# Low parts of the output weights at the front of attention, low parts of the attention on VectorE, and one side product a tile later

## What was changed

The nine low parts of the router and output weights (woT), which GpSimd took one by one between tiles from tile 8 on, come ahead of its first attention work. The low part of each finished attention unit moves from GpSimd to VectorE, and from four to six tiles behind the unit's last tile. The q side of group 1 and the two v sides behind it come one tile later, and so do the first maxima of group 1.

```diff
-    SIDE_AT = {0: 4, 3: 5, 4: 6, 5: 7, 7: 8, 8: 9, 10: 10, PER_GROUP + 8: 11}
+    SIDE_AT = {0: 4, 4: 5, 5: 6, 6: 7, 7: 8, 8: 9, 10: 10, PER_GROUP + 8: 11}
...
-    for n, count in enumerate((3, 3, 2, 0, 2, 2, 2, 1, 1, 1, 1, 1, 1, 1, 1, 1, 2) + (1,) * (PER_GROUP * (GROUPS - 2) - 5)):
+    for n, count in enumerate((3, 3, 2, 0, 0, 2, 3, 2, 1, 1, 1, 1, 1, 1, 1, 1, 2) + (1,) * (PER_GROUP * (GROUPS - 2) - 5)):
...
-    SHARE_AT, HIGH_AT, LOW_AT, TURN_AT, PARTS_AT = LAG + 1, LAG + 1, LAG + 1, LAG + 5, LAG + 5
+    SHARE_AT, HIGH_AT, LOW_AT, TURN_AT, PARTS_AT = LAG + 1, LAG + 1, LAG + 3, LAG + 5, LAG + 5
...
     def run_pool(pool, redo=False):
-        def att_low(u):
-            pool.wait_ge(att_hi_set, u + 1)
-            G.tensor_tensor(att_lo[u % 2][:, :, :], att[u % 2][:, :, :], att_hi[u % 2][:, :, :], ALU.subtract).then_inc(att_lo_set, 1)
...
-                yield G.tensor_tensor(lo[:, row, at], raw[:, row, at], hi[:, row, at], ALU.subtract).then_inc(late_split, 1)
+                G.tensor_tensor(lo[:, row, at], raw[:, row, at], hi[:, row, at], ALU.subtract).then_inc(late_split, 1)
...
-        LATE_FROM = 8
         REST_AT = {0: 3, 2: 4}
-        late = low_parts()
+        low_parts()
         peaks(0)
         side_remainder(2)
...
-            for u in units_at(t, LOW_AT):
-                att_low(u)
-            if t >= LATE_FROM and not units_at(t, LOW_AT):
-                next(late, None)
-        for _ in late:
-            pass
...
     def run_dve(dve, redo=False):
+        def att_low(u):
+            dve.wait_ge(att_hi_set, u + 1)
+            V.tensor_tensor(att_lo[u % 2][:, :, :], att[u % 2][:, :, :], att_hi[u % 2][:, :, :], ALU.subtract).then_inc(att_lo_set, 1)
...
             for u in units_at(t, SHARE_AT):
                 normalize(u)
+            for u in units_at(t, LOW_AT):
+                att_low(u)
```

More of the change, by code:

```diff
@@ L2032, in run_dve @@
                 parts(u)
-        def att_low(u):
-            dve.wait_ge(att_hi_set, u + 1)
-            V.tensor_tensor(att_lo[u % 2][:, :, :], att[u % 2][:, :, :], att_hi[u % 2][:, :, :], ALU.subtract).then_inc(att_lo_set, 1)
         def last_parts():
```

## What the kernel has to compute

```python
def reference(x, cond, ...):
    hs = gru_scan(x, h0=cond, W, W_b, U, U_b)            # 1024 steps, width 256
    q, k, v = hs_pos @ Wq.T, hs_pos @ Wk.T, hs_tok @ Wv.T  # 16 query heads, 4 key/value groups, head 64
    q = rotate_pairs(q, q_phase_angle)
    att = q @ k.T / 8 + exp(alibi_log_slopes) * (pos_q - pos_k)
    att = softmax(where(causal, att, -inf))
    x = x + (att @ v).reshape(T, 1024) @ Wo.T
    f = haar_gated(x, sigmoid(silu(cond @ W1.T + b1) @ W2.T + b2))
    top2 = softmax(top_k(f @ Wg.T + bg, 2))              # 8 experts of rank 64
    return x + sum(top2 * 2 * gelu(f @ W1e.T) @ W2e.T)
```

## Where the time went without the edit

| | |
|---|---|
| median of 3 runs | 254.94 us (254.63 to 256.43) |
| the profiled execution's own time | 255.12 us |
| its span on the slowest core | 253.3 us (cores 251.5 to 253.3) |
| busy in the span | PE 215.9, DVE 178.6, ACT 174.4, POOL 111.6 us |
| chain that ended last | PE 26%, ACT 15%, POOL 8%, issue 6%, DVE 5% |
| granted TensorE clock | 0.99 to 1.00 on all cores |

### One profiled run, no edit

The page is one execution under the profiler, slowest core; times in us unless marked ns, Lnnn a source line. Parts: engine busy times, 40 slices in busy tenths (PEclk is TensorE's granted clock), DMA queues, the critical chain, the costliest instruction groups (busy, mean ns, idle before and its releaser), DMA issues.

```text
span 253.3 us, 7240 instructions; the slowest of 8 cores (251.5 to 253.3 us)
## 1 busy us (share of the span) xinstructions
PE 215.9 (85%) x2805; PEld 150.2 (59%) x2805; DVE 178.6 (70%) x552; ACT 174.4 (69%) x452; POOL 111.6 (44%) x197
## 2 busy tenths in 40 slices
PE   0097899999898999998888889798988898999992
PEld 0034566565565887677767766445564465668872
DVE  4548976877767899997677776653988575772671
ACT  4556786886687778644536993865996878796550
POOL 3434000003432000486544554074669999989120
PEclk9999999999999999999999999999999999999999
DMA  5689700000000000000000000110011010000001
GB/s 115 182 260 297 214 1 3 0 3 1 0 5 0 3 0 3 1 3 3 3 3 1 3 3 3 43 23 1 21 44 23 1 23 3 4 0 3 3 4 52
DMA packets 8542, 8.56 MB, mean 34 GB/s; under 512 B 2486, under 2 KB 6774, under 8 KB 8502
## 3 DMA queue, kind: packets, MB, share of 16 engines
q1 hardware_dynamic: 7664, 7.25, 10.5%
q10 hardware_dynamic: 838, 0.79, 1.1%
HBM read 6.73 MB, written 0.26 MB: 28 GB/s over the span
## 4 chain that ended last, share of the span: by engine, by line
PE 26%; ACT 15%; POOL 8%; issue 6%; DVE 5%; DVEq 0%; POOLq 0%; ACTq 0%
PE gru_bank L1290 7%; POOL probs_lo L1835 5%; ACT k_a L679 4%; PE gru_bank L1493 3%; ACT off L791 3%; POOL woT_lo L1799 2%; PE att_bank L2237 2%; PE att_bank L2211 2%; PE att_bank L2186 2%; PE att_bank L2292 1%; ACT probs L1909 1%; ACT probs_hi L1910 1%; PE att_bank L2187 1%; PE att_bank L2158 1%; PE att_bank L2355 1%
## 5 line engine op out<-in xcount | busy, mean ns | idle before, releaser
L1835 POOL TENSOR_TENSOR probs_lo<-probs,probs_hi 128x512 f16<-128x512 f32 (+3 forms) x48 | 43.9, 933 | 6.8 <-ACT probs_hi L1910 6.2
L1979 DVE TENSOR_REDUCE peak<-att_bank 128x1 f32<-128x512 f32 (+3 forms) x48 | 25.7, 555 | 17.1 <-PE att_bank L2161 9.8
L1909 ACT ACTIVATE probs<-att_bank 128x512 f32<-128x512 f32 (+3 forms) x48 | 23.9, 499 | 9.1 <-PE att_bank L2189 8.7
L1910 ACT ACTIVATE probs_hi<-att_bank 128x512 f16<-128x512 f32 (+3 forms) x48 | 24.0, 501 | 0.0
L791 ACT ACTIVATE off<-gru_bank 128x128 f16<-128x128 f32 x32 | 8.9, 278 | 20.6 <-PE gru_bank L1493 17.8
L1242 PE MATMUL gru_bank<-xT_hi,w_hi 128*128 128x512 f16 x24 | 8.7, 522 | 12.3 <-ACT w_hi L645 12.3
L2186 PE MATMUL att_bank<-q_a,k_a 97*128 97x512 f16 (+3 forms) x48 | 15.8, 329 | 2.5 <-ACT probs_hi L1910 1.7
L1109 DVE SCALAR_TENSOR_TENSOR off_rh<-gru_bank,by_r 128x128 f16<-128x128 f32 x32 | 9.3, 291 | 11.8 <-PE gru_bank L1290 11.8
L2158 PE MATMUL att_bank<-k_a,q_a 67*128 67x512 f16 (+3 forms) x48 | 15.3, 330 | 2.2 <-DVE peak L1979 1.2
L2187 PE MATMUL att_bank<-q_b,k_b 128*128 128x512 f16 (+3 forms) x48 | 15.7, 326 | 0.0
L1290 PE MATMUL gru_bank<-off,w_hi 128*128 128x64 f16 x128 | 9.3, 195 | 5.6 <-ACT off L791 3.0
(11 more groups left out here) (359 smaller groups left out, 765.7 us busy)
## 6 DMA issues: line engine op xcount, KB each, us to landing
xT<-in_xT SPq DMA_DIRECT2D x2, 512.0 KB, 6.8
wo_raw<-in_woT SPq DMA_DIRECT2D x2, 512.0 KB, 7.8
w_raw<-in_W ACTq DMA_DIRECT2D x1, 512.0 KB, 9.2
w_raw<-in_W SPq DMA_DIRECT2D x1, 512.0 KB, 4.7
wq_raw<-in_wqT SPq DMA_DIRECT2D x1, 512.0 KB, 6.4
w_raw<-in_w1T SPq DMA_DIRECT2D x1, 512.0 KB, 8.2
w_raw<-in_w2T SPq DMA_DIRECT2D x1, 512.0 KB, 10.8
k_b<-k_a SPq DMA_DIRECT2D x4, 128.0 KB, 2.4
```

Source lines behind the costliest of these rows:

```text
L1835: G.tensor_tensor(tile_view(probs_lo[r], t), tile_view(probs[r], t), tile_view(probs_hi[r], t), ALU.subtract).then_inc(probs_split, 1)
L1909: A(tile_view(probs[r], t), tile, ACT.Exp, scale=SCORE_SCALE)
L1910: A(tile_view(probs_hi[r], t), tile, ACT.Exp, scale=SCORE_SCALE).then_inc(probs_set, 1)
L1979: V.tensor_reduce(peak[:, c, g, qb:qb + 1], m_bank[turns.index(("max", i)) % 2][:, 0:max_width(i)], AX.X, ALU.max).then_inc(peak_done, 1)
```

## Measured

New time over old: 1.0034, so close to no change.

| | before | after |
|---|---|---|
| median | 254.92 us (21 runs, 254.49 to 256.43) | 255.89 us (21 runs, 253.92 to 265.56) |
| ratio | | 1.0034, 95% interval 1.002 to 1.0047 |
| span of the slowest core in the profile | 253.3 us | 254.2 us |
| median of the cores, per die | 252.3 and 252.8 us | 252.5 and 252.5 us |
| granted TensorE clock, mean by core | 0.992 to 1.000 | 0.991 to 1.000 |

The change made the kernel about 0.9 us slower, where 251.5 us had been forecast. The run at 265.56 us, in which all four cores of one die had a mean clock of 0.85 to 0.86, is left out of the ratio.

A forecast was written before the change was run, and what follows sets the result against it. The prediction took GpSimd's queue to bound attention between 190 and 220 us. From 254.9 us it took 2.7 for TensorE's idle and 0.7 for the later q side, giving 251.5 us, range 249.2 to 254.0.

The forecast's parts named there:

- GpSimd's queue sets the pace there: Attention, 190 to 220 us: GpSimd, busy 9.26, 9.84 and 9.40 us of ten, was taken as the limit.
- The woT parts fit into 6.90 us of waiting at the front and should cost nothing.: Front of attention: eight output-weight low parts, some 5.3 us, fit where GpSimd waited 6.90 us for the first peak.
- The att_lo cost VectorE 0.43 us each, 3.0 us where 1.9 to 3.7 of ten are free, and stand two tiles before their reader.: Attention: seven low parts of finished units, some 4.7 us on GpSimd, add 3.0 us to VectorE, which has room.
- The later q side keeps 0.7 us.: Second half's first exponentials: 1.21 us of ScalarE copies no longer precede them; about 1 us kept at most, 0.7 counted.
- The strongest way to a loss that I named: Attention: seven moved low parts and bunched maxima lengthen VectorE's queue, giving back 3 us and more: 255.5 us; no own chance.
- the 1.0 us with which it reached 255.5: Group-1 maxima one tile later in attention: "a bit more" loss beyond the 3 us given back, reaching 255.5 us.
- Two thirds of TensorE's idle, 2.7 us.: Attention, 190 to 220 us: relieving GpSimd recovers two thirds of TensorE's 3.9 us idle, 2.7 us.
- That ScalarE would be the next limit: Attention: once GpSimd is faster, ScalarE's exponentials, together with TensorE's row of products, set the pace; no separate size.

## Looking back

### Why the prediction was wrong

**The outcome and its cause.** The forecast was 251.5 us, 3.4 us faster; the kernel became 0.9 us slower, 254.92 to 255.89 us (ratio 1.0034, interval 1.002 to 1.0047), which is within 1%. The change consists of three pieces whose worth cancels on a core whose TensorE clock stays up: the output weights' low parts at the front gain 1.43 us, the attention's low parts on VectorE lose 0.58, the later q side loses 0.87. With all three such a core needs 86.02 us from its first instruction of attention to its first high part of the expert mixture, against 86.01 before. What makes the median slower is a fourth thing: TensorE's granted clock falls to 0.50 for some 3.4 us on some cores, near 195 us, in both kernels. Before the change this cost nothing, since GpSimd's queue set the pace there (86.02 us); after it, it costs 1.2 us (87.23). The slowest of eight cores gives the time, and in 16 of 20 runs of the changed kernel it was such a core. With 1.2 us taken off the spans of these cores, an estimate, the slowest span is 253.12 us on average instead of 254.00, and 32 runs of the kernel before have 253.15. With filler matmuls in TensorE's idle places the fall was gone from all 88 core spans, and all profiled cores stood at 86.00 to 86.08 us; the timed ratio of that kernel, 1.0012 with an interval of 0.9986 to 1.0039, points the same way but doesn't prove it by itself.

**"GpSimd's queue sets the pace there", for 190 to 220 us, because it was busy 9.26, 9.84 and 9.40 us of ten.** Right for the tiles 16 to 24, wrong from there to tile 47. With both moves of low parts, and with the front move alone, tiles 16 to 20 took 4.24 instead of 5.26 us, and with the front move alone tiles 20 to 24 took 5.87 instead of 6.27. But tiles 24 to 47, about 207 to 234 us, took 26.76 us in each of the kernels, within 0.02, with and without the attention's low parts on GpSimd, whose busy time there fell from 25.06 to 23.05 us. An engine that is busy 94% of a stretch there had just enough room.

**"The woT parts fit into 6.90 us of waiting at the front and should cost nothing."** Right. They took 5.2 us, from 157.2 to 162.5 us on the slowest core, and GpSimd still waited 1.41 us for the first maximum. Taken alone, with the fillers, this move brought the kernel before to a ratio of 0.9951 (0.9937 to 0.9965), the best of all that was run.

**"The att_lo cost VectorE 0.43 us each, 3.0 us where 1.9 to 3.7 of ten are free, and stand two tiles before their reader."** The sum put this at nothing, and the step failed. VectorE works in program order, and the two low parts of q (1.41 us) stand ahead of one att_lo, so TensorE waited 0.65 us for it where it turns the unit; with att_lo left on GpSimd it did not wait there. Nor is 0.43 us the price of each. In the kernel with both moves of low parts and the fillers, three of the seven, ahead of which GpSimd was idle, took 0.41 or 0.42 us; one that was still running when GpSimd's subtractions paused took 0.65, and the three others, beside such subtractions, took 0.80, 0.83 and 1.38: 4.9 us in sum. By an estimate, 0.80 less 0.41, some 0.4 of the 0.65 us of waiting are this price and the rest is the place in the queue. My 0.43 came from an operation that reads att_bank, not one that reads two tiles of SBUF; it took 0.43 although GpSimd was subtracting beside it. The Trainium skill, page "GPSIMD Engine Reference", section "1. Specifications", says that GpSimd shares its SBUF interfaces with VectorE, with contention for VectorE's instructions with two SBUF inputs; these durations agree. The whole move costs 0.58 us: 84.57 us without it, 85.15 with it. It loses 0.8 by tile 24 and gains 0.2 behind the last tile, where GpSimd's last remainders no longer stand behind an att_lo.

**"The later q side keeps 0.7 us."** The sign was wrong: 0.87 us lost. The first half was right, the exponentials of tile 4 start 1.1 us earlier. But the maxima that had been spread over tiles 4 to 7 now came as two, three and two in tiles 5 to 7, and the third of tile 6 waits for a bank that VectorE frees only behind the low parts of q. The v side and the scores of tile 7 stand behind it on TensorE, and tile 7 starts 0.92 us late. With this piece alone the kernel took 256.31 us, ratio 1.0058 (1.0038 to 1.0078). The strongest way to a loss that I named, VectorE's queue with 0.43 us for each of seven att_lo and the maxima a little more, pointed at the right engine. It had 3 us where 0.58 and 0.87 were measured, and the 1.0 us with which it reached 255.5 stood on no row; that the median came near 255.5 is luck.

**"Two thirds of TensorE's idle, 2.7 us."** This is the term that failed most: both low-part moves gave 0.85 us, the better one alone 1.43. Of the 3.9 us that TensorE was idle in the three windows, the trace of before puts 1.6 down to GpSimd's remainders, 1.0 to VectorE's maxima and 0.7 to ScalarE's exponentials; the prediction took a share of the whole without asking what each wait was for. That ScalarE would be the next limit was right: with the front move it was busy 4.24 us of 4.24 from tile 16 to tile 20. The arithmetic is off a little too: two thirds of 3.9 are 2.6, and the rows give 5.4 and 4.9 us for the two kinds of work where 5.3 and 4.7 were written.

**What no step of it had.** I read a clock of 1.00 on the profiled core and left the clock out. Three other cores of the same profile had 0.992. The fall was there to be seen, and that it cost nothing was a property of GpSimd's queue, which the change took away.

Left open: why the median of the kernel with the later q side alone rose by about 1.4 us, where the traces show 0.87 up to the experts' mixture and the mean of the core spans 1.04. Open is also why the changed kernel with fillers has a slowest span of 253.54 us on average, over 11 runs, and not the 253.12 of the estimate. The front move was not run without fillers.

### What to carry to other kernels

Price an engine's relief by the wait that ends last at each tile, not by its busy share: here 94% busy was no limit from tile 24 to tile 47, and 97% was one from tile 16 to tile 20. Before work moves to another in-order engine, look at what stands ahead of it in that queue and at who reads beside it, and when a group of operations is moved, see what stands behind it in program order. And if slack hides a disturbance that strikes some cores, such as a fall of the clock, taking the slack away brings the disturbance into the time of the slowest core; remove its cause together with the slack.

### What the runs showed of the hardware

- A two-input subtraction of 128x256 float32 and float16 tiles in SBUF took 0.41 to 0.43 us on VectorE where GpSimd was idle as it began, and 0.65 to 1.38 us where GpSimd was already at its own two-input subtractions. On GpSimd it took 0.67 to 0.70 us, so beside a busy GpSimd VectorE was in most cases the slower of the two.
- Behind a stretch in which TensorE waited repeatedly (0.68 and 0.39 us for VectorE's maxima among others, busy 1.77 of 3 us), its granted clock was 0.50 for some 3.4 us, on 31% of the core spans of the changed kernel and on 20 to 25% of those of the kernel before. The same waits on other cores left the clock at 1.00. Seven filler matmuls of 0.11 us in the idle places brought the fall to none in 336 core spans of four kernels, whose means are 0.995 and more. Where 0.995 was looked at, core 2 of the kernel with the front move alone, the clock was 1.00 from 190 to 242.5 us and 0.84 behind that, which is behind the first high part of the mixture (84.56 us after the start of attention, at 242.5 us).
